# Self-attention of a decoder layer: one group of probability transposes moved ahead of a key chunk, PSUM banks and ScalarE's order dealt anew, and identity transposes at the start of TensorE's program

## The chip, the core and the metric

The kernel runs on one core of one Trainium2 chip. The metric is the time of one execution on the device in microseconds (us). A core has five engines that run their own instruction streams and meet at semaphores: TensorE (PE in the profile; its weight loads are PEld), VectorE (DVE), ScalarE (ACT), GpSimd (POOL), and SyncE (SP), which here only issues DMA transfers. TensorE writes into eight PSUM banks; the other engines read them.

## What is computed

A decoder layer over 32 sequences of 64 tokens, 512 wide: causal self-attention with 32 heads, a windowed cross-attention, and a routed feed-forward block, each on a normalised input and with a residual. The change touches the self-attention alone:

```
x = x + attn(layernorm(x))
def attn(x):
    q, k, v = (x @ W.T + b, split into 32 heads of 16)
    scores = einsum('bhqd,bhkd->bhqk', q, k) / 4
    att = softmax(where(causal, scores, -inf))
    out = einsum('bhqk,bhkd->bhqd', att, v)
    return out @ Wo.T + bo
```

## The kernel before

Three phases follow each other in one program: `attention_phase` (to about 300 us of the profile), `window_phase` (to about 565 us) and `expert_phase`. The self-attention is unrolled over eight duos d = 0 to 7 of 256 tokens; a duo has two halves p = 0 and 1 of 128 tokens (two sequences). Weights and activations of the projections are split into a high and a low part, and three products (L119, in `split3`) stand for one product in float32.

One duo on TensorE, for half 0: `scores(d, 0)` (L600 the causal mask, L608 the products); the output projection of the half before; `values(d, 0)`; then three of the four key chunks of the next duo, K0, K1, K2, each twelve matmuls of 128x256; then the four groups of probability transposes `prob_transposes(d, 0, r)` (L619, four transposes each, written P00 to P03); then K3; then `attend(d, 0)` (L633). Half 1 has the same form with the query chunks Q0 to Q3 and the groups P10 to P13.

Around it: VectorE takes the row maxima off the scores (L458, L460, `less_max`), and then the row sums (L466) and their reciprocals (L468). ScalarE takes the exponential (L341, `exp`), and reads the key chunks (L330, `k_out`, two activations each), the query chunks (L336) and the transposed groups (L348, `probT_out`) out of the banks. GpSimd multiplies the probabilities by the reciprocals (L287, `normalise`), after which TensorE may transpose them. Every engine works strictly in the written order.

The units K0, P00 and so on share four PSUM banks (banks 4 to 7 of the chip, numbered 0 to 3 in the table `BANK` at L180). A unit waits until the unit that was in its bank before has been read. In the table before, K0 is in bank 2, K1 in 3, K2 in 0, then P00 in 3, P01 in 2, P02 in 0 (behind K2) and P03 in 3. `AHEAD` says that key and query chunks are made one duo ahead.

The start, before the loop over duos: TensorE waits for step 11 of the constants (the last that GpSimd writes, L272), turns the normalised rows of duo 0 by eight transposes (`x_transposes`, L564), then makes K0 to K3 and Q0 to Q3 of duo 0, and turns the rows of duo 1. The rows come from VectorE (L432, `xln`). ScalarE writes the high part of the turned rows (L319), VectorE the low part (L437) and the low part of the weights (L485), in two halves of each matrix, between those. A key chunk needs both low parts; its first six matmuls need the first half of the key weights, the other six the second half. ScalarE reads K0 to K3, splits the value weights (L325), and then reads Q0 to Q3.

Of the kernel before, what the change touches and what calls it, by code (L numbers as in the profile page):

```python
# [8 lines left out]
P = 128  # L9
# [123 lines left out]
def attention_phase(nc, ctx, sems, psum, consts, x, wqT, bq, wkT, bk, wvT, bv, woT, bo, y, out, spare):  # L133
# [5 lines left out]
    def sem(name):  # L139
# [14 lines left out]
    ident, ident_b, const_step = consts.ident, consts.ident_b, consts.step  # L154
# [22 lines left out]

    score = psum[0:4]

    BANK = {"Y1": 0, "V0": 1, "K0": 2, "K1": 3, "K2": 0, "P00": 3, "P01": 2, "P02": 0, "P03": 3, "K3": 1, "O0": 2,  # L180
            "Q0": 0, "Y0": 3, "V1": 1, "Q1": 2, "Q2": 0, "P10": 2, "P11": 3, "P12": 0, "P13": 2, "Q3": 1, "O1": 3,
            "X0": 1, "X1": 2}
    AHEAD = {"X0": 2, "X1": 2, "Y1": -1}
    AHEAD.update({f"{n}{c}": 1 for n in "KQ" for c in range(4)})
    work = Banks(nc, sems, "a_work", psum[4:8], BANK, AHEAD, DUOS - 1)

# [129 lines left out]
    def scalar(act, window):  # L316
        def x_hi(m, p):
            work.wait_full(act, f"X{p}", m)
            act.activation(xT[m % 2][0][:, :, p * P:(p + 1) * P], work.tile(f"X{p}")[:].rearrange("p (k t) -> p k t", k=KC),  # L319
                           ACT.Copy).then_inc(xhi_ready, 1)  # L320

        def split_weight(n, h):
            k = slice(h * KC // 2, (h + 1) * KC // 2)
            act.wait_ge(w_loaded[n][h], 16)
            act.activation(w_hl[n][0][:, k, :], w_f[n][:, k, :], ACT.Copy).then_inc(w_hi, 1)  # L325

        def k_out(m, c):
            work.wait_full(act, f"K{c}", m)
            for e in range(2):
                ins = act.activation(kT[m % 2][:, c, e, :], work.tile(f"K{c}")[:, 0:2 * P], ACT.Identity,  # L330
                                     bias=bk_par[:, e, c:c + 1], scale=par_of[:, e:e + 1])
            ins.then_inc(work.freed_sem(f"K{c}"), 1)

        def q_out(m, c):
            work.wait_full(act, f"Q{c}", m)
            act.activation(qT[:, c, :], work.tile(f"Q{c}")[:, 0:2 * P], ACT.Identity,  # L336
                           bias=bq_col[:, c:c + 1], scale=HD ** -0.5).then_inc(work.freed_sem(f"Q{c}"), 1)

        def exp(m, p, r):
            wait(act, score_freed[r], 2 * m + p + 1)  # L340
            act.activation(prob[:, r], prob[:, r], ACT.Exp).then_inc(exp_done, 1)  # L341

        def probT_out(m, p, r):
            u = f"P{p}{r}"
            work.wait_full(act, u, m)
            if m == 0:
                act.wait_ge(w_lo, 4)
            act.activation(probT[:, r], work.tile(u)[:].rearrange("p (g t) -> p g t", g=4), ACT.Copy)\  # L348
               .then_inc(work.freed_sem(u), 1)

        def o_hi(m, p):
            work.wait_full(act, f"O{p}", m)
            act.activation(oT[0][:], work.tile(f"O{p}")[:].rearrange("p (g t) -> p g t", g=4), ACT.Copy)\
               .then_inc(ohi_ready, 1)

        for h in range(2):
            split_weight("k", h)
        for p in range(2):
            x_hi(0, p)
        for h in range(2):  # L360
            split_weight("q", h)
        act.wait_ge(bias_loaded, 32)
        act.wait_ge(par_ready, 1)
        act.activation(bq_col[:], bq_col[:], ACT.Copy, scale=HD ** -0.5).then_inc(bias_scaled, 1)
        for e in range(2):
            act.activation(bk_par[:, e, :], bk_col[:], ACT.Copy, scale=par_of[:, e:e + 1]).then_inc(bias_scaled, 1)
        act.wait_ge(bias_scaled, 3)
        for c in range(4):
            k_out(0, c)
        for h in range(2):  # L370
            split_weight("v", h)
        for c in range(4):
            q_out(0, c)
        for p in range(2):
            x_hi(1, p)
        for h in range(2):
            split_weight("o", h)

        for d in range(DUOS):
            more = d < DUOS - 1  # L380
            if not more:
                window.k_out(0)
                window.q_out(0)
            for r in range(3):
                exp(d, 0, r)
            if more:
                k_out(d + 1, 0)
            exp(d, 0, 3)
            if more:
                for c in range(1, 3):  # L390
                    k_out(d + 1, c)
            for r in range(4):
                probT_out(d, 0, r)
            if more:
                k_out(d + 1, 3)
            o_hi(d, 0)
            if more:
                q_out(d + 1, 0)
            else:
                window.apply_norm(1)  # L400
            for r in range(4):
                exp(d, 1, r)
            if more:
                for c in range(1, 3):
                    q_out(d + 1, c)
            for r in range(4):
                probT_out(d, 1, r)
            if more:
                q_out(d + 1, 3)
            o_hi(d, 1)  # L410
            if d + 2 < DUOS:
                for p in range(2):
                    x_hi(d + 2, p)
            if d == DUOS - 2:
                window.apply_norm(0)
                window.scale_biases()
# [141 lines left out]
    def tensor(pe, window):  # L558
        def x_transposes(m, p):
            u = f"X{p}"  # L560
            wait(pe, xln_ready, 2 * m + p + 1)
            work.wait_free(pe, u, m)
            for c in range(KC):
                ins = pe.transpose(work.tile(u)[:, c * P:(c + 1) * P], xln[:, p, c * P:(c + 1) * P], ident[:])  # L564
            ins.then_inc(work.full_sem(u), 1)

        def transposed(m, name, c, halves=None):

            u = f"{name}{c}"
            if u == "K0":  # L570
                for p in range(2):
                    work.wait_read(pe, f"X{p}", m)
            work.wait_free(pe, u, m)
            w = w_hl[name.lower()]
            half = KC // 2
            for h in range(2):
                if halves is not None:
                    pe.wait_ge(w_lo, halves + h)
                ins = split3(pe, work.tile(u)[:, 0:2 * P], lambda a, k: w[a][:, h * half + k, c * P:(c + 1) * P],
                             lambda b, k: xT[m % 2][b][:, h * half + k, :], half, start=h == 0, stop=h == 1)  # L580
            ins.then_inc(work.full_sem(u), 1)
# [32 lines left out]
        def prob_transposes(m, p, r):  # L614
            u = f"P{p}{r}"
            wait(pe, prob_ready, 8 * m + 4 * p + r + 1)
            work.wait_free(pe, u, m)
            for g in range(GROUPS):
                ins = pe.transpose(work.tile(u)[:, g * P:(g + 1) * P], prob[:, r, 2 * g:2 * g + 2, :], ident[:])  # L619
            ins.then_inc(work.full_sem(u), 1)  # L620
# [23 lines left out]
            split3(pe, work.tile(u)[:], lambda a, k: oT[a][:, k, :],  # L644
                   lambda b, k: w_hl["o"][b][:, k, :], KC).then_inc(work.full_sem(u), 1)

        pe.wait_ge(const_step, 11)
        for p in range(2):
            x_transposes(0, p)
        for name, halves in (("K", 1), ("Q", 3)):  # L650
            for c in range(4):
                transposed(0, name, c, halves)
# [3 lines left out]
        for d in range(DUOS):  # L656
            more = d < DUOS - 1
            if not more:
                window.key(0)
            scores(d, 0)  # L660
            if not more:
                window.query(0)
            if d > 0:
                out_projection(d - 1, 1)
            if not more:
                window.query_read()
            values(d, 0)
            if more:
                for c in range(3):
                    transposed(d + 1, "K", c)  # L670
            for r in range(4):
                prob_transposes(d, 0, r)
            if more:
                transposed(d + 1, "K", 3)
            attend(d, 0)
            scores(d, 1)
            if more:
                transposed(d + 1, "Q", 0)
            out_projection(d, 0)
            values(d, 1)  # L680
            if more:
                for c in range(1, 3):
                    transposed(d + 1, "Q", c)
            else:
                window.scores(0, 0)
            for r in range(4):
                prob_transposes(d, 1, r)
            if more:
                transposed(d + 1, "Q", 3)
            attend(d, 1)  # L690
            if d + 2 < DUOS:
                for p in range(2):
                    x_transposes(d + 2, p)
# [1105 lines left out]
```

## Time and profile before

| | |
|---|---|
| median of three runs | 824.08 us (822.41 to 825.96) |
| the profiled execution | 823.08 us, of which 821.4 us are its span |
| TensorE matmuls busy | 772.1 us, 94% of the span |
| VectorE, ScalarE, GpSimd busy | 62%, 53%, 39% |
| mean granted TensorE clock | 0.985 of full speed |

The span goes from the first to the last instruction. Engines overlap, so shares do not add up. In the rows of single matmuls a duration contains the time through the array; the time that a matmul takes from the stream is the distance between two starts.

### The profile page before, as it was taken

Reading aid. Unit: us, or ns where it says so; the run is one execution under the profiler, and the core shown is the slowest. Engines: PE = TensorE matmul, PEld = TensorE weight load, DVE = VectorE, ACT = ScalarE, POOL = GpSimd, SP = SyncE. Lnnn points to the kernel's source line nnn. Section 1 sums busy time; section 2 is a strip of 40 time slices with the busy share of each in tenths; the row PEclk is TensorE's granted clock in tenths of the full one; section 3 lists DMA queues with packets and bytes.
Section 4 is the critical chain, followed back from the end, with each engine's and each line's share of the span. In section 5 each row is a group of like instructions: output and inputs, shape, how many; then the busy total and the mean of one; then the engine's idle time right before and its main releaser. Section 6 shows DMA issues by size and latency. Waiting matters only on the chain. (4 is left out here: it accounts for less than half of the span.)

```text
span 821.4 us, 30456 instructions
## 1 busy us (share of the span) xinstructions
PE 772.1 (94%) x12874; PEld 649.5 (79%) x12874; DVE 511.3 (62%) x1088; ACT 435.4 (53%) x905; POOL 317.7 (39%) x393
## 2 busy tenths in 40 slices
PE   5899999999999888999999999986999999999996
PEld 5788888888888666777777777754898898898894
DVE  5768877788876965776776776623554354355342
ACT  5645455554554466898888888853432332332330
POOL 3423334433433542262242242214562462462462
PEclk9999999999999998999999999997999999999999
DMA  7111102023101021342422323204120120120110
GB/s 274 61 38 43 54 26 79 3 78 117 53 28 41 27 81 40 132 162 77 115 64 77 115 64 132 88 28 161 58 78 27 51 77 26 51 77 0 51 52 26
DMA packets 31454, 58.07 MB, mean 71 GB/s; under 512 B 3872, under 2 KB 4128, under 8 KB 31392
## 3 DMA queue, kind: packets, MB, share of 16 engines
q1 hardware_dynamic: 31392, 57.18, 21.4%
q8 instruction: 46, 0.75, 0.4%
q14 instruction: 16, 0.13, 0.1%
HBM read 44.59 MB, written 12.58 MB: 70 GB/s over the span
## 5 line engine op out<-in xcount | busy, mean ns | idle before, releaser
L287 POOL TENSOR_TENSOR a_stage<-a_stage,a_rs 128x512 f32<-128x512 f32 x64 | 65.7, 1045 | 106.4 <-DVE a_rs L468 106.2
L1020 DVE TENSOR_REDUCE b_mx<-bank 128x8 f32<-128x384 f32 x128 | 67.8, 550 | 24.2 <-PE bank L1150 24.2
L1492 ACT ACTIVATE c_relu<-bank 128x256 f32<-128x256 f32 x64 | 24.3, 380 | 100.6 <-PE bank L119 100.6
L954 ACT ACTIVATE b_probT<-bank 128x512 f32<-128x512 f32 x128 | 66.4, 605 | 20.4 <-PE bank L1163 20.2
L119 PE MATMUL bank<-c_xT_hi,e_up_hi 128*128 128x256 f32 x256 | 72.3, 283 | 1.5 <-DVE c_xT_lo L1547 1.5
L119 PE MATMUL bank<-c_xT_lo,e_up_hi 128*128 128x256 f32 x256 | 72.1, 282 | 0.0
L119 PE MATMUL bank<-c_xT_hi,e_up_lo 128*128 128x256 f32 x256 | 72.1, 282 | 0.0
L892 POOL TENSOR_TENSOR b_kmask<-b_k_flat,b_place_of 128x1024 f32<-128x1024 f32 x32 | 60.0, 1895 | 31.0 <-PE bank L1150 31.0
L1024 DVE TENSOR_TENSOR b_prob<-bank,b_mx 128x384 f32<-128x384 f32 x128 | 67.4, 548 | 0.0
L341 ACT ACTIVATE a_stage<-a_stage 128x512 f32<-128x512 f32 x64 | 40.3, 630 | 49.3 <-DVE a_stage L460 48.9
L1163 PE MATMUL bank<-ident,b_prob 128*128 128x128 f32 x512 | 63.7, 278 | 0.1
L1163 PEld LDWEIGHTS bank<-ident,b_prob 128*128 128x128 f32 x512 | 57.6, 143 | 5.2 <-issue 5.2
L1437 POOL TENSOR_TENSOR c_hid_lo<-c_hidden,c_hid_hi 128x256 fp32r<-128x256 f32 x64 | 54.4, 863 | 15.3 <-ACT c_hid_hi L1496 15.0
L949 ACT ACTIVATE b_prob<-b_prob 128x384 f32<-128x384 f32 x128 | 58.7, 530 | 0.0
L1182 PEld LDWEIGHTS bank<-b_vaug,b_probT 128*32 128x32 f32 x4096 | 37.9, 109 | 17.8 <-issue 15.9
L119 PEld LDWEIGHTS bank<-c_xT_hi,e_up_hi 128*128 128x128 f32 x256 | 48.9, 191 | 2.2 <-issue 1.9
L119 PE MATMUL bank<-c_down_hi,c_hid_hi 128*128 128x512 f32 x128 | 50.6, 396 | 0.0
L119 PE MATMUL bank<-c_down_lo,c_hid_hi 128*128 128x512 f32 x128 | 50.5, 395 | 0.0
L119 PE MATMUL bank<-c_down_hi,c_hid_lo 128*128 128x512 f32 x128 | 50.5, 395 | 0.0
L941 ACT ACTIVATE b_vaug<-bank 64x256 f32<-64x256 f32 x128 | 49.1, 384 | 1.1
L876 POOL TENSOR_TENSOR b_veps<-b_mv,b_eps 128x1 f32<-128x1 f32 x16 | 3.1, 192 | 120.6 <-DVE b_mv L1013 120.6
L119 PEld LDWEIGHTS bank<-c_xT_lo,e_up_hi 128*128 128x128 f32 x256 | 48.9, 191 | 0.3
(201 smaller groups left out, 2159.8 us busy)
## 6 DMA issues: line engine op xcount, KB each, us to landing
a_xin<-in_x SPq DMA_DIRECT2D x8, 512.0 KB, 4.0
a_xres<-in_x SPq DMA_DIRECT2D x16, 256.0 KB, 3.4
after_attention<-a_yo SPq DMA_DIRECT2D x16, 256.0 KB, 2.0
b_xin<-after_attention SPq DMA_DIRECT2D x16, 256.0 KB, 2.7
b_xres<-after_attention SPq DMA_DIRECT2D x16, 256.0 KB, 3.3
b_cin<-in_ctx SPq DMA_DIRECT2D x16, 256.0 KB, 2.9
b_cin_v<-in_ctx SPq DMA_DIRECT2D x16, 256.0 KB, 2.7
after_window<-b_yo SPq DMA_DIRECT2D x16, 256.0 KB, 2.7
```

Of the source, the lines that this page charges most:

```text
L119: last = pe.matmul(out, lhs(a, c), rhs(b, c), start=start and n == 0, stop=stop and n == len(passes) - 1)
L287: pool.tensor_tensor(prob[:, r], prob[:, r], rs[:, r].unsqueeze(2).to_broadcast([P, GH, SEQ]), ALU.mult).then_inc(prob_ready, 1)
L341: act.activation(prob[:, r], prob[:, r], ACT.Exp).then_inc(exp_done, 1)
L892: ins = pool.tensor_tensor(kmask[:, e:e + 2, PADL:PADL + DIM], k_flat[:].unsqueeze(1).to_broadcast([P, 2, DIM]), place_of[:, e:e + 2].unsq ...
L941: ins = act.activation(vaug[e * KROWS:(e + 1) * KROWS, v * 8 + h * 4:v * 8 + h * 4 + 4, :, e * XHD:(e + 1) * XHD], work.tile(u)[v * KROWS: ...
L949: act.activation(prob[p][:, r, :, 0:KEYS], prob[p][:, r, :, 0:KEYS], ACT.Exp).then_inc(exp_done, 1)
L954: act.activation(probT[:, r], work.tile(u)[:].rearrange("p (g t) -> p g t", t=P), ACT.Copy)\
L1020: dve.tensor_reduce(mx[:, r, :], scores_of(r), AX_X, ALU.max).then_inc(mx_ready, 1)
L1024: dve.tensor_tensor(prob[p][:, r, :, 0:KEYS], scores_of(r), mx[:, r].unsqueeze(2).to_broadcast([P, 2 * HQ, KEYS]), ALU.subtract)\
L1163: ins = pe.transpose(work.tile(u)[:, g * P:(g + 1) * P], prob[p][:, r, 2 * g:2 * g + 2, :], ident[:])
L1182: ins = pe.matmul(work.tile(u)[j * QB:(j + 1) * QB, at:at + VC], probT[:, r, 2 * s + pair, j * QB:(j + 1) * QB], vaug[:, blk, g, :], start ...
L1437: pool.tensor_tensor(hid[1][:, c, :], hidden[:, c % 2, :], hid[0][:, c, :].bitcast(F32), ALU.subtract)\
```

## The change

In TensorE's program the identity matrix is transposed 22 times into a score bank as soon as the identity is written (step 4 of the constants, L259), ahead of the transposes of duo 0's rows, and ten times more behind them. The wait for step 11 moves behind those ten. In each duo but the last, P00 moves from behind K2 to between K1 and K2. P00 to P03 now use banks 2, 3, 2, 0 in place of 3, 2, 0, 3, and O0, the output of `attend(d, 0)`, uses bank 3 in place of 2. ScalarE does all four exponentials before it reads K0, then reads K0, K1, P00, K2, P01 to P03 and K3.

```diff
-    BANK = {"Y1": 0, "V0": 1, "K0": 2, "K1": 3, "K2": 0, "P00": 3, "P01": 2, "P02": 0, "P03": 3, "K3": 1, "O0": 2,
+    BANK = {"Y1": 0, "V0": 1, "K0": 2, "K1": 3, "P00": 2, "K2": 0, "P01": 3, "P02": 2, "P03": 0, "K3": 1, "O0": 3,
...
+        def turn_identity(times):
+            for _ in range(times):
+                pe.transpose(score[3][:, 0:P], ident[:], ident[:])
-        pe.wait_ge(const_step, 11)
+        pe.wait_ge(const_step, 4)
+        turn_identity(22)
         for p in range(2):
             x_transposes(0, p)
+        turn_identity(10)
+        pe.wait_ge(const_step, 11)
```

On TensorE at the start of the program, bank3 is the score bank, and bank5 and bank6 take the turned rows (of before and after the change, as a difference):

```order
+L649 MATMUL bank3<-ident 128x128 x22
 L564 MATMUL bank5<-ident,a_xln 128x128 x4
 L564 MATMUL bank6<-ident,a_xln 128x128 x4
+L649 MATMUL bank3<-ident 128x128 x10
 L119 MATMUL bank6<-a_xT0_hi,a_wk_hi 128x256
 L119 MATMUL bank6<-a_xT0_lo,a_wk_hi 128x256
```

The two blocks of identity transposes stand on either side of the eight transposes of the rows, and nothing else at the start has moved.

On ScalarE in duo 0, as a difference, the exponentials are the rows from a_stage0 to a_stage0, the reads of key chunks those into a_kT1 (bank6 is K0, bank7 K1, bank4 K2, bank5 K3), and the reads of transposed groups those into a_stage1:

```order
-L341 ACTIVATE a_stage0<-a_stage0 128x512 x3
+L341 ACTIVATE a_stage0<-a_stage0 128x512 x4
 L330 ACTIVATE a_kT1<-bank6,a_bk_par,a_par_of 128x256 x2
-L341 ACTIVATE a_stage0<-a_stage0 128x512
 L330 ACTIVATE a_kT1<-bank7,a_bk_par,a_par_of 128x256 x2
+L348 ACTIVATE a_stage1<-bank6 128x512
 L330 ACTIVATE a_kT1<-bank4,a_bk_par,a_par_of 128x256 x2
 L348 ACTIVATE a_stage1<-bank7 128x512
 L348 ACTIVATE a_stage1<-bank6 128x512
 L348 ACTIVATE a_stage1<-bank4 128x512
-L348 ACTIVATE a_stage1<-bank7 128x512
```

The fourth exponential now stands ahead of the read of K0, and the read of the first group ahead of the read of K2. On TensorE the same place reads, as a difference:

```order
 L119 MATMUL bank7<-a_xT1_lo,a_wk_hi 128x256
 L119 MATMUL bank7<-a_xT1_hi,a_wk_lo 128x256
+L619 MATMUL bank6<-ident,a_stage0 128x128 x4
 L119 MATMUL bank4<-a_xT1_hi,a_wk_hi 128x256
 L119 MATMUL bank4<-a_xT1_lo,a_wk_hi 128x256
```

P00 stands between the last matmul of K1 and the first of K2. Between the last matmul of K2 and the group that uses K2's bank (bank4) there stood two groups before, and there stand two now.

## Rows read from the trace of the kernel before

**Rows 1.** Page, part 1: busy us of each engine, share of span, instructions

```profile
PE 772.1 (94%) x12874; PEld 649.5 (79%) x12874; DVE 511.3 (62%) x1088; ACT 435.4 (53%) x905; POOL 317.7 (39%) x393
```

**Rows 2.** Waits of TensorE, first 340 us: total us, times, longest

```profile
PE bank L619 <- ACT a_kT L330: 2.0, 6, 0.3
```

**Rows 3.** Timeline of TensorE at the start: start us, duration us, instruction

```profile
8.04 1.94 PE L564 MATMUL bank<-ident,a_xln 128*128 128x128 f32 x8 [8.04 <-DVE a_xln L432]
11.59 0.55 PE L119 MATMUL bank<-a_xT_hi,a_wk_hi 128*128 128x256 f32 x1 [1.61 <-DVE a_xT_lo L437]
...
15.35 0.34 PE L119 MATMUL bank<-a_xT_hi,a_wk_lo 128*128 128x256 f32 x1
...
26.44 1.07 PE L564 MATMUL bank<-ident,a_xln 128*128 128x128 f32 x8 [0.66 <-ACT a_qT L336]
```

**Rows 4.** Timeline of the other engines at the start

```profile
3.18 0.29 POOL L259 TENSOR_SCALAR_AFFINE_SELECT ident<-ident 128x128 f32<-128x128 f32 x1 [0.17 <-issue]
...
7.34 1.00 DVE L432 TENSOR_SCALAR a_xln<-a_xin,a_mv,a_rstd 128x512 f32<-128x512 f32 x2 [1.17 <-POOL a_rstd L278]
...
8.26 1.22 DVE L485 TENSOR_TENSOR a_wk_lo<-a_stage,a_wk_hi 128x1024 fp32r<-128x1024 f32 x1
...
10.01 0.60 ACT L319 ACTIVATE a_xT_hi<-bank 128x512 fp32r<-128x512 f32 x1 [0.26 <-PE bank L564]
...
10.64 0.69 DVE L437 TENSOR_TENSOR a_xT_lo<-bank,a_xT_hi 128x512 fp32r<-128x512 f32 x1 [0.16 <-ACT a_xT_hi L319]
11.25 1.22 DVE L485 TENSOR_TENSOR a_wk_lo<-a_stage,a_wk_hi 128x1024 fp32r<-128x1024 f32 x1
```

**Rows 5.** Timeline of TensorE in duo 1, around the transposed groups

```profile
71.37 0.28 PE L119 MATMUL bank<-a_xT_hi,a_wk_hi 128*128 128x256 f32 x1
...
72.69 0.28 PE L119 MATMUL bank<-a_xT_hi,a_wk_lo 128*128 128x256 f32 x1
72.81 1.04 PE L619 MATMUL bank<-ident,a_stage 128*128 128x128 f32 x8
74.18 1.11 PE L619 MATMUL bank<-ident,a_stage 128*128 128x128 f32 x8 [0.33 <-ACT a_kT L330]
75.05 0.36 PE L119 MATMUL bank<-a_xT_hi,a_wk_hi 128*128 128x256 f32 x1
75.25 0.28 PE L119 MATMUL bank<-a_xT_lo,a_wk_hi 128*128 128x256 f32 x1
```

**Rows 6.** Timeline of VectorE, ScalarE and GpSimd in duo 1, the same place

```profile
69.01 0.69 DVE L460 TENSOR_TENSOR a_stage<-bank,a_mx 128x512 f32<-128x512 f32 x1
...
70.14 1.02 ACT L330 ACTIVATE a_kT<-bank,a_bk_par,a_par_of 128x256 f32<-128x256 f32 x2 [2.49 <-PE bank L119]
71.05 0.63 ACT L341 ACTIVATE a_stage<-a_stage 128x512 f32<-128x512 f32 x1
71.58 1.02 ACT L330 ACTIVATE a_kT<-bank,a_bk_par,a_par_of 128x256 f32<-128x256 f32 x2
73.02 1.02 ACT L330 ACTIVATE a_kT<-bank,a_bk_par,a_par_of 128x256 f32<-128x256 f32 x2 [0.42 <-PE bank L119]
...
67.89 1.04 POOL L287 TENSOR_TENSOR a_stage<-a_stage,a_rs 128x512 f32<-128x512 f32 x1 [3.52 <-DVE a_rs L468]
```

**Rows 7.** Timeline of TensorE and GpSimd in duo 0, around the transposed groups

```profile
34.66 0.28 PE L119 MATMUL bank<-a_xT_hi,a_wk_hi 128*128 128x256 f32 x1
...
37.12 0.66 PE L619 MATMUL bank<-ident,a_stage 128*128 128x128 f32 x4 [0.86 <-POOL a_stage L287]
...
43.33 1.17 PE L633 MATMUL bank<-a_stage,a_vbd 128*32 128x64 f32 x64
...
36.03 4.04 POOL L287 TENSOR_TENSOR a_stage<-a_stage,a_rs 128x512 f32<-128x512 f32 x4
```

**Rows 8.** Windows: busy us of PE, PEld, DVE, ACT, POOL; granted clock; DMA; GB/s

```profile
39.00:43.00 4.00, 3.80 (x18) 3.40 (x19) 1.74 (x6) 1.61 (x3) 3.09 (x5) 0.57 0.00 0
8.00:12.00 4.00, 2.35 (x10) 2.01 (x11) 3.53 (x5) 2.95 (x5) 0.00 (x0) 1.00 0.75 256
```

More of the change, by code:

```diff
@@ L383, in scalar @@
                 window.q_out(0)
-            for r in range(3):
+            for r in range(4):
                 exp(d, 0, r)
             if more:
-                k_out(d + 1, 0)
-            exp(d, 0, 3)
+                for c in range(2):
+                    k_out(d + 1, c)
+            probT_out(d, 0, 0)
             if more:
-                for c in range(1, 3):
-                    k_out(d + 1, c)
-            for r in range(4):
+                k_out(d + 1, 2)
+            for r in range(1, 4):
                 probT_out(d, 0, r)
@@ L668, in tensor @@
             if more:
-                for c in range(3):
+                for c in range(2):
                     transposed(d + 1, "K", c)
-            for r in range(4):
+            prob_transposes(d, 0, 0)
+            if more:
+                transposed(d + 1, "K", 2)
+            for r in range(1, 4):
                 prob_transposes(d, 0, r)
```

## The prediction, made before the changed kernel had run

> **What bounds the kernel now.** I read the page's busy times first, then the waits of TensorE, then three stretches of the timeline. TensorE is busy for 94% of the span and no other engine for more than 62% [rows 1], so a change pays where it shortens TensorE's own stream or a pause in it. Three places matter. At the start TensorE does nothing until 8.04 us, pauses again for 1.61 us, and then runs its first 18 key matmuls at half pace: 17 starts from 11.59 to 15.35 us are 0.22 us apart, against 1.44 / 12 = 0.12 us for a key chunk in duo 1 [rows 3, 5]. That is the lower of the two levels of the clock (1.2 and 2.4 GHz), although the window from 8 to 12 us is shown with a granted clock of 1.00 [rows 8]; at the start I go by the starts, not by that column. In duos 1 to 6 the same pause returns six times: the group P02, in the bank of K2, waits until ScalarE has read K2 [rows 2, 5]. In duo 0 TensorE waits for GpSimd's normalised probabilities, and afterwards the clock falls [rows 7, 8]. Everything else of the span is untouched.
>
> **The identity transposes.** The identity is finished at 3.18 + 0.29 = 3.47 us [rows 4]. Eight transposes at the start took 1.94 us with the last one's way through the array; the pace comes out at about 0.21 us at the low level, and at 0.11 us at the high one (seven steps in 1.04 less 0.28, duo 1) [rows 3, 5]. So 22 of them last 4.6 us if the clock stays low, to 8.2 us. Before, the clock rose 3.8 us after the key matmuls had begun without a break, at 15.35 us. If it rises as soon here, at 7.3 us, about 18 turns are done by then and the last four take 0.4 us: the block ends at 7.8 us, ahead of the rows, which let TensorE start at 8.04 [rows 3]. The turns then cost nothing, and the eight real transposes run at 0.11 us.
>
> What is late next is a chain through three engines. VectorE is done with the first half of the low weights at 9.4 us; the turned rows are read by ScalarE some 0.8 us earlier than its 10.01 us, so at about 9.2 to 9.8 [rows 4]. VectorE's two low parts then run back to back from 9.4 and end near 10.7, in place of 10.64 + 0.69 = 11.33. TensorE follows 0.26 us behind, as now (11.59 less 11.33): K0 starts at 10.95, which is 0.64 us earlier. The ten further turns (1.1 us, from 9.1 us) end at 10.2 and are covered by this wait; without that cover they would cost their 1.1 us.
>
> K0 cannot use all of that. Its second six matmuls need the second half of the low key weights, 1.22 us on VectorE behind the low parts [rows 4]: ready at 11.9, used at 12.0, so TensorE waits about 0.35 us. From there 42 matmuls of K0 to K3 at 0.12 us end at 17.05 us. Before, the eighteenth started at 15.35 and 31 more steps of 0.12 us lead to about 19.1. **Gain 2.0 us.** ScalarE's reads of the chunks, its split of the value weights and the reads of the query chunks follow the chunks in a row, and move by the same 2.0 us; so does the start of duo 1's transposes, from 26.44 to 24.4 [rows 3]. From there on TensorE's stream is what ends the span, so the gain is kept. Its bounds: none at all, if the clock stays low until K0 is under way and the 22 turns overrun the rows by 0.2 us; nothing beyond 2.1, since VectorE's chain is already the limit.
>
> The Trainium skill, page "TensorE: Matmul & The Clock Gate", section "Part 1: The HAM clock gate", says that the point at which the clock rises is not tied to the kernel's start and differs from run to run, and that the ramp is under 1% of a typical kernel's span. By that sentence the 7.3 us above may be early or late by some of the 22 turns; the sum would range over the same bounds, 0 to 2.1 us.
>
> **P00 ahead of K2, duos 1 to 6.** The pause looks as if it should go, and by my reading it does not. Before, K2's last matmul starts at 72.69, ScalarE reads K2 from 73.02 to 74.04, and the group in K2's bank starts at 74.18, 1.49 us after that matmul [rows 5, 6]. Two groups stand between (72.81 to about 73.68), which leaves TensorE standing for 0.50 us. Afterwards P00 is gone from there, but P01 and P02 stand between, and the group behind K2's read is now P03. It is still two groups of 0.44 us against 1.49 us: the same 0.50 us. ScalarE is no later: it is free when K2 is full in both orders. Nothing gained.
>
> Two small costs come on top. P00 now needs bank 2, that of K0, so it waits for ScalarE's read of K0, and the fourth exponential stands ahead of that. VectorE's last subtraction ends at 69.70; the exponential takes 0.53 us of ScalarE's stream (71.05 to 71.58), so to 70.26; K0's read of 1.02 us ends at 71.28 [rows 6]. With the 0.14 us seen between read and matmul P00 starts at 71.42, against 71.37 when K1 is done [rows 5]: 0.05 us. GpSimd's first group is ready at 68.93, long before [rows 6]. And each turn from transposes to key matmuls costs 0.20 in place of 0.12 us for the first step (75.05 to 75.25, part of which the row of 0.36 us shows) [rows 5]; there is one more such turn: 0.08 us. Neither is absorbed, since K2 and with it its read move too. **Cost 6 x 0.13 = 0.8 us.** Bounds: 6 x 0.50 = 3.0 us gained if the pause does go, and 6 x 0.5 = 3 us lost if P00's wait is as long as P02's was. I take 0.8, which is worked out on the same duo. The earlier fourth exponential frees VectorE's last row sum by 0.4 us, on which nothing waits, as GpSimd is still busy with the groups before.
>
> **Duo 0.** Here P00 is ready only at 37.07 us by GpSimd [rows 7]. TensorE now reaches it behind K1 at 34.66 and not behind K2, so it stands for 2.46 us at one stretch; K2's 1.5 us then fill the waits for P01 and P02. P03, behind K2's read, starts near 40.4 us, K3 near 40.9, and `attend` at 42.45, in place of 43.33: 0.9 us gained, if the clock stays up. Before, it fell behind a pause of 0.86 us and the slow arrival of the other groups, one each 1.01 us for 0.44 us of work: the granted clock is 0.57 on average over 39 to 43 us, which is 3.4 us at the low level [rows 7, 8]. The new pause is longer, so I expect a fall again, and now with K2 or K3 under it: such a fall costs up to half of 3.4 us, 1.7. Bounds: 0.9 us gained, 0.8 us lost. I take **nothing**, the middle. These times are those before the shift of 2.0 us, which moves all alike.
>
> **The sum.** 823.08 - 2.0 + 0.8 + 0 = 821.9 us for an execution like the profiled one (821.4 us of span and 1.7 around it). The median of the runs shown is 1.0 us above it, so I forecast 824.08 - 1.2 = 822.9 us. The bank and order of O0, and duo 7, which has no key chunks, change nothing that waits.
>
> **The rivals.** *The pause behind K2 goes.* If ScalarE's read of K2 is hidden in the new order, six times 0.50 us come off, and duo 0 gives its 0.9: 824.08 - 2.0 - 3.0 + 0.8 - 0.9 = 819.0 us, faster by 0.6%. For it: the order and the banks were both dealt anew, and the waits named are of this place [rows 2]. Against it: the count of two groups between K2 and its bank's next user. *The start gives nothing.* The turned identity is mostly zeros, and no row shows that such work raises the clock; then VectorE's chain keeps its times, TensorE overruns by 0.2 us, and the time is 824.08 + 0.2 + 0.8 = 825.1 us. *Slower.* The read of K0 stands behind the fourth exponential, which waits for VectorE's fourth subtraction, and in all seven duos TensorE now waits behind it with K2, K3 and all else queued. There is 0.05 us less than none to spare, so every 0.1 us by which that subtraction slips costs 0.7 us in all. From a slip of 0.8 us on, the time is above 824.08 - 2.0 + 0.8 + 5.6 = 828.5 us, slower by 0.5%. Against it: VectorE's work up to that subtraction has no wait in duo 1, and nothing ahead of it was changed.
>
> **Chances.** The forecast with duo 0 and the start anywhere in their bounds, 0.74; the pause goes, 0.08; the start gives nothing, 0.13; slower by the read of K0, 0.05. The likeliest case runs from 824.08 - 2.1 - 0.9 + 0.8 = 821.9 less 1 us of scatter to 825; the second rival lies inside. The range of 820.0 to 825.6 us leaves out the first and the last rival and some scatter: the runs of before alone span 3.5 us, or 0.4%. A measurement of this kernel can tell about 0.5%, 4.1 us, from no change. Faster by more than that 0.09, within it 0.86, slower 0.05.
>
> **What would show it.** In the profile of the changed kernel: the first row's transposes near 8.04 us and eight of them within 1.1 us; K0 near 10.95 us with all key matmuls 0.12 us apart and a pause of some 0.35 us after the sixth; duo 1's row transposes near 24.4 us. In duos 1 to 6 a wait of the L619 group for L330 of about 0.33 us, now just ahead of K3, still six times; if it is gone, my count was wrong. A wait of P00 above 0.2 us in each duo would make it the last rival. In duo 0 one pause of about 2.5 us, and the clock behind it. Each of duos 1 to 6 should be longer by 0.1 us, not shorter by 0.5. The forecast is wrong if the median is outside the range, or if the start and the loop miss in opposite directions.

## The result and the profile after

| | before | after |
|---|---|---|
| median of 20 runs | 824.02 us (819.76 to 830.05) | 820.30 us (814.30 to 824.54) |
| profiled execution, its span | 823.08, 821.4 us | 820.41, 818.7 us |
| mean granted TensorE clock in it | 0.985 | 0.981 |

The ratio of the times is 0.9945, with a 95% interval of 0.9922 to 0.9968: 4.5 us faster (2.6 to 6.4), where 1.2 were forecast. The median lies inside the forecast's range, near its lower end; that the change would be hidden in the scatter was wrong. The page's first row, against [rows 1]:

```profile
PE 778.1 (95%) x12906; PEld 656.7 (80%) x12906; DVE 509.9 (62%) x1088; ACT 436.0 (53%) x905; POOL 316.9 (39%) x393
```

TensorE is busier by 6.0 us and the span is shorter by 2.7. The 32 added matmuls and their weight loads are the only difference in the counts. The timeline of TensorE at the start, against [rows 3]:

```profile
3.53 4.95 PE L649 MATMUL bank<-ident 128*128 128x128 f32 x22 [3.53 <-POOL ident L259]
8.27 1.68 PE L564 MATMUL bank<-ident,a_xln 128*128 128x128 f32 x8
...
11.58 0.36 PE L119 MATMUL bank<-a_xT_hi,a_wk_hi 128*128 128x256 f32 x1 [0.53 <-DVE a_xT_lo L437]
11.77 0.28 PE L119 MATMUL bank<-a_xT_lo,a_wk_hi 128*128 128x256 f32 x1
...
24.95 1.07 PE L564 MATMUL bank<-ident,a_xln 128*128 128x128 f32 x8 [0.66 <-ACT a_qT L336]
```

All 22 identity transposes (the turns) go at the low pace, and the last ends 0.23 us after the rows are there (8.27 us, where TensorE could start at 8.04 before); the eight transposes still begin slowly. So K0 starts where it did. But its matmuls now stand 0.12 us apart where they stood 0.22 apart, and duo 1's rows are turned 1.49 us earlier. Duo 1 around the groups, against [rows 5]:

```profile
70.08 0.63 PE L619 MATMUL bank<-ident,a_stage 128*128 128x128 f32 x4
70.46 0.36 PE L119 MATMUL bank<-a_xT_hi,a_wk_hi 128*128 128x256 f32 x1
...
71.98 1.03 PE L619 MATMUL bank<-ident,a_stage 128*128 128x128 f32 x8
73.34 0.63 PE L619 MATMUL bank<-ident,a_stage 128*128 128x128 f32 x4 [0.33 <-ACT a_kT L330]
```

P00 stands ahead of K2 without a wait, and the pause behind K2 is there as before, now ahead of P03: 1.36 us from the start of the two groups to that of the last, where [rows 5] have 1.37. The waits of TensorE in the first 340 us, against [rows 2], show it six times again:

```profile
PE bank L619 <- POOL a_stage L287: 5.3, 7, 2.2
PE bank L649 <- POOL ident L259: 3.5, 1, 3.5
PE bank L619 <- ACT a_kT L330: 2.0, 6, 0.3
```

The first row holds duo 0's new single pause of 2.2 us. The clock falls there as it did before (window of the changed kernel in duo 0, columns as in [rows 8]):

```profile
36.00:40.00 4.00, 4.00 (x25) 4.00 (x24) 3.22 (x10) 2.34 (x6) 3.06 (x5) 0.61 0.01 2
```

Piece by piece, with TensorE's row transposes (L564) as marks between the duos:

| us | before | after |
|---|---|---|
| start of duo 1's row transposes | 26.44 | 24.95 |
| duo 0 | 33.94 | 34.08 |
| duo 1 | 33.31 | 33.34 |
| duo 2 | 34.33 | 34.41 |
| duo 3 | 35.11 | 33.37 |
| duos 4, 5 | 33.33, 33.32 | 33.35, 33.36 |

What the prediction priced adds up to about the -1.2 us that it forecast: -1.5 at the start, +0.1 in duo 0, some 0.03 us per duo. That is partly luck, as the start gave 0.5 us less than forecast and the order cost some 0.6 us less. The largest item is one that it never looked at: 1.74 us in duo 3. The timeline of the kernel before has a pause there in the middle of the score products (L608), which wait for nothing that the profile shows:

```profile
129.41 1.16 PE L608 MATMUL bank<-a_kT,a_qT 32*64 32x128 f32 x58
131.92 0.44 PE L608 MATMUL bank<-a_kT,a_qT 32*64 32x128 f32 x6 [1.35 <-issue]
```

In the changed kernel the 64 products run in one piece:

```profile
128.17 1.21 PE L608 MATMUL bank<-a_kT,a_qT 32*64 32x128 f32 x64
```

Nothing in the diff touches those products, except that 63 instructions more stand ahead of them in the program (30519 in place of 30456 in all).

### The profile page after: what moved, and what is told of

The parts are those of the page before. It is cut to its first block and busy times, and to the rows that moved or that the text cites. A ratio compares the mean times of both kernels' runs of the same rounds, so it can differ in the third digit from the quotient of the medians.

```text
span 818.7 us, 30519 instructions
## 1 busy us (share of the span) xinstructions
PE 778.1 (95%) x12906; PEld 656.7 (80%) x12906; DVE 509.9 (62%) x1088; ACT 436.0 (53%) x905; POOL 316.9 (39%) x393
## 5 line engine op out<-in xcount | busy, mean ns | idle before, releaser
L119 PEld LDWEIGHTS bank<-c_xT_hi,e_up_lo 128*128 128x128 f32 x256 | 49.0, 191 | 0.0
```

Of the source, the lines that this page charges most:

```text
L119: last = pe.matmul(out, lhs(a, c), rhs(b, c), start=start and n == 0, stop=stop and n == len(passes) - 1)
```

## How the runs were compared

Executions of one kernel scatter by 3 to 12 us, and some two thirds of that variance goes with the mean granted clock of the execution: over 303 executions, within each kernel, 0.01 less clock goes with 7.3 us more (correlation -0.83; the table was made with 7.2, which moves no entry by more than 0.1). Beside each ratio I therefore give the difference of the means **at equal granted clock**, by that slope, with about 95% bounds. The turns and the added products write a bank that is overwritten before anything reads it. The correction also takes out what a pause costs by lowering the clock, so the raw ratio stands beside it; where the two tell different stories, as for e7, the text says so. Where a single number is named below it is this one.

| run | edit against before | ratio (95%) | us at equal clock |
|---|---|---|---|
| e3 | the change | 0.992 (0.989 to 0.995) | -5.7 ± 0.8 |
| e1 | the turns alone | 0.991 (0.988 to 0.994) | -7.6 ± 1.0 |
| e2 | order, banks, ScalarE alone | 1.001 (0.998 to 1.004) | +0.8 ± 0.8 |
| e4 | the change, P03 in bank 1, K3 in bank 0 | 0.993 (0.990 to 0.996) | -6.6 ± 1.0 |
| e5 | 32 tiny products at the start | 0.993 (0.990 to 0.996) | -5.4 ± 1.3 |
| e6 | 4 long products at the start | 0.990 (0.985 to 0.994) | -7.5 ± 0.8 |
| e7 | e4 with the start's chunks re-ordered | 0.992 (0.988 to 0.995) | -9.5 ± 1.2 |
| e8 | 4 tiny products | 0.998 (0.996 to 1.000) | -1.5 ± 0.9 |
| e9 | 96 tiny products | 1.007 (1.004 to 1.009) | +2.5 ± 1.0 |
| e10 | 32 tiny products in duo 7 | 0.999 (0.997 to 1.001) | -0.5 ± 1.0 |
| e11 | 32 tiny products in the expert phase | 1.001 (0.999 to 1.003) | +0.7 ± 1.0 |
| e12 | the change with long products for turns | 0.995 (0.992 to 0.997) | -4.2 ± 1.1 |
| e13 | e7 with long products for turns | 0.989 (0.985 to 0.992) | -9.2 ± 1.3 |
| e14 | before, row loads issued later | 0.996 (0.993 to 0.999) | -2.9 ± 1.1 |

## Experiment group 1: which part pays

e1 has only the turns and the moved wait, e2 only the loop's new order, banks and ScalarE's order, e3 is the changed kernel again, and e4 takes the pause behind K2 away:

```
e4, against the changed kernel:
-    BANK = {... "P03": 0, "K3": 1, ...
+    BANK = {... "P03": 1, "K3": 0, ...
```

> The start's part alone: 22 identity transposes ahead of the rows, ten behind them, the wait for step 11 behind those; order, banks and ScalarE as before. Theory A (the whole gain is made before duo 1's row transposes, by earlier and faster key matmuls): ratio about 0.9955 to 0.998, that is 1.5 to 3.5 us less than before, and duo 1's row transposes start near 24.9 us, where before they start at 26.44. Theory B (the order in the loop gives most of the 4 us): ratio 0.998 to 1.000. In duo 0 the three waits for GpSimd (0.86, 0.34, 0.34 us) stay in both.

> The loop's part alone: P00 ahead of K2, banks and ScalarE's order as in the change; the start as before. Theory A: ratio 1.000 within 0.2%, each of duos 1 to 6 longer by 0.03 to 0.05 us, duo 0 longer by 0.15 us or shorter, by where the clock falls, and the pause of 1.35 us in the score products of duo 3 (L608, put down to issue) either gone or not, as it belongs to neither part. Theory B: ratio 0.995 to 0.998, with that pause gone here and still there with the turns alone.

> The changed kernel itself, beside its two parts on one chip. Theory A: like the turns alone within 0.2%, 0.995 to 0.998. Theory B: like the order alone. For the start: the block of 22 turns lasts 4.95 us in the first profile, with duo 1's row transposes at 24.95 us; if the rise of the clock moves against the kernel's start from run to run, that block lasts 4.2 to 4.95 us here and those transposes start between 24.4 and 24.95.

> The changed kernel with the banks of P03 and K3 exchanged (P03 in 1, K3 in 0). P03 then no longer waits for the read of K2 but for VectorE's read of the values, which ends earlier, and K3 waits for the read of K2 0.44 us later. If the pause behind K2 is what its bank costs: the six waits of 0.33 us of L619 for L330 go, each of duos 1 to 6 is shorter by 0.45 us, 2.7 us in all, ratio to before 0.991 to 0.994. If TensorE is held by ScalarE's order and not by the bank: no change against the changed kernel.

The turns alone give 7.6 us, over three times what the start can hold: K0 to duo 1's row transposes is all that they can shorten. Neither theory allowed for that (1.5 to 3.5 us, or up to 1.6), and e3's 0.992 lies outside both as well. The order costs 0.8 ± 0.8. In the profile of e1 the clock rises earlier than in the changed kernel, with the same 22 turns ahead (eight transposes in 1.05 us, not 1.68):

```profile
3.53 4.93 PE L649 MATMUL bank<-ident 128*128 128x128 f32 x22 [3.53 <-POOL ident L259]
8.27 1.05 PE L564 MATMUL bank<-ident,a_xln 128*128 128x128 f32 x8
9.16 1.26 PE L649 MATMUL bank<-ident 128*128 128x128 f32 x10
11.11 0.35 PE L119 MATMUL bank<-a_xT_hi,a_wk_hi 128*128 128x256 f32 x1 [0.69 <-DVE a_xT_lo L437]
```

e4's timeline of duo 1 shows the pause gone; the three groups behind K2 run in one piece, and K3 comes 1.28 us after their start:

```profile
72.58 1.47 PE L619 MATMUL bank<-ident,a_stage 128*128 128x128 f32 x12
73.86 0.39 PE L119 MATMUL bank<-a_xT_hi,a_wk_hi 128*128 128x256 f32 x1
```

An undisturbed duo lasts 32.90 us in e4, 33.35 in the changed kernel and 33.32 in the kernel before. So the bank of K2 is the cause of the pause, and it is worth 0.45 us a duo. At e4's start two chunks of duo 0 wait 1.11 us each for reads by ScalarE, since the banks follow each other differently there; duo 1's row transposes start at 26.91 us and not at 24.95. The first of the two (timeline of e4):

```profile
17.45 0.39 PE L119 MATMUL bank<-a_xT_hi,a_wk_hi 128*128 128x256 f32 x1 [1.11 <-ACT a_kT L330]
```

## Experiment group 2: the work of the turns, or their place in the program

e5 has as many added matmuls as e1, but they do next to nothing: products of one column, called tiny below. e6 does the opposite: four products of 512 columns, busy as long as the turns, but only 15 instructions more. e7 mends e4's start.

```
e5, against the kernel before, behind the wait for step 11:
+        for _ in range(32):
+            pe.matmul(score[3][0:32, 0:1], ident_b[0:32, 0:32], ident_b[0:32, 0:1], ...)
e6, in place of the 22 and the 10 turns, three times and once:
+            pe.matmul(score[3][:], ident[:], ident[:].unsqueeze(1).to_broadcast([P, 4, P]), ...)
e7, against e4, TensorE at the start:
-        K0 K1 K2 K3 Q0 Q1 Q2 Q3
+        K0 K1 K2 Q1 K3 Q3 Q0 Q2
```

> The kernel before with 32 products of one column (32x32 by 32x1, bf16, on the 16-bit identity) behind the wait for step 11 and ahead of the rows: as many instructions as the 32 identity transposes add (64 with the weight loads), under 2 us of time inside the first wait, and too little work to raise the clock. Theory C (TensorE's later pauses put down to issue depend on where its instructions lie in the stream, and the 64 added ones moved them to cheaper places): ratio 0.993 to 0.996, with the pauses above 0.5 us in the window phase near 308 (L1150), 530 (L1182) and 540 us (L1163) as in every run with the turns, and not near 306, 316, 526 and 535. Theory A (all is made by the clock at the start): ratio 1.000 within 0.2% and duo 1's row transposes at 26.4 us.

> The kernel before with the start kept busy by few instructions: three float32 products of the identity with 512 columns ahead of the rows, one behind them, the wait for step 11 behind that. Eight instructions in place of 64; the length of the block is open, some 5 us by the pace of the transposes. Theory A: ratio as with the turns alone, 0.990 to 0.994, duo 1's row transposes at 24.5 to 25 us. Theory C: the start gains its 1.5 to 2 us and no more, ratio 0.9975 to 0.9985, with the window phase's pauses where the kernel before has them, within a few us.

> The changed kernel with P03 in bank 1 and K3 in bank 0, and the start in the order K0, K1, K2, Q1, K3, Q3, Q0, Q2 (ScalarE alike, with the split of the value weights between the reads), so that the exchange of banks costs nothing there. Each of duos 1 to 6 lasts 32.9 us in place of 33.35 and the two waits of 1.11 us at the start are gone, with duo 1's row transposes near 24.2 us: 3 us less than the changed kernel, ratio to before 0.986 to 0.990.

In e5's timeline the clock is as late as in the kernel before: eight transposes in 1.97 us (before: 1.94), and K0 at the same time. Duo 1's row transposes start at 26.57 us, 0.13 later than before (in two further executions of e5, group 4, at 27.41 and 27.35).

```profile
6.01 1.00 PE L649 MATMUL bank<-ident_b 32*32 32x1 bf16 x32 [6.01 <-POOL ident_b L272]
7.96 1.97 PE L564 MATMUL bank<-ident,a_xln 128*128 128x128 f32 x8 [0.94 <-DVE a_xln L432]
11.55 0.55 PE L119 MATMUL bank<-a_xT_hi,a_wk_hi 128*128 128x256 f32 x1 [1.62 <-DVE a_xT_lo L437]
```

And yet it is 5.4 us faster than the kernel before. That share of e1's 7.6 us is not warming. The rest, 2.2 us (± 1.6), fits what the warm start gives in e1's profile, where duo 1's row transposes start at 24.48 us, 1.96 earlier than before; the forecast had 2.0. With e2's +0.8 the three make -6.8, and e3 measures -5.7 ± 0.8. e6 keeps the engine as busy as the turns do (timeline of e6), warms it as well and is level with e1, with 15 instructions in place of 63:

```profile
3.53 5.35 PE L649 MATMUL bank<-ident 128*128 128x512 f32 x6 [3.53 <-POOL ident L259]
8.72 1.04 PE L564 MATMUL bank<-ident,a_xln 128*128 128x128 f32 x8
```

That alone could mean that the count does not matter. The next runs vary it. e7's duos last 32.89 to 32.91 us where nothing disturbs them, and its row transposes of duo 1 start at 23.94 us, as expected. At equal clock it is 3.8 us below e3, but its raw ratio of 0.992 missed the expected 0.986 to 0.990.

## Experiment group 3: how many instructions, and where

> The kernel before with four products of one column at the start (eight instructions with the weight loads, as many as the long products add), which do nothing for the clock. All differences here are means at the same granted clock. Theory C (places in the stream): 4 to 6 us less than before, like the 32 tiny products (5.4 us less). If only a shift of dozens of instructions matters, or the long products gained more at the start: less than 1.5 us.

> The kernel before with 96 products of one column at the start (192 instructions). They take 2.5 to 6 us, of which 2 us are covered by the wait for the rows. Theory C with a place that matters and not the presence of anything: the time may lie anywhere from 7 us less to 3 us more, and differs from that of the 32 (5.4 us less) by more than 2 us. If the presence of early work on TensorE is what counts, in whatever number: 3 to 6 us less than before.

> The kernel before with the 32 products of one column in duo 7, ahead of P00 and inside its wait of 0.70 us for GpSimd: what lies behind is shifted by 64 instructions (the window and expert phases and the end of the attention), what lies ahead is not. Theory C with the cost in the window phase's loop: 4 to 6 us less than before. With the cost in the attention's unrolled stream: within 1 us of before.

> The kernel before with the 32 products of one column at the start of the expert phase, inside its wait of 6.4 us for the rows: only the expert phase is shifted. Theory C with the cost in the expert phase's loop: 4 to 6 us less than before; with the cost ahead of it: within 1 us.

The edits are e5's with 4 or 96 products, or with 32 put ahead of duo 7's transposed groups or at the head of `expert_phase`. Seven instructions more (e8) give 1.5 us, where 4 to 6 were expected; 63 give 5.4; 191 (e9) cost 2.5, or 5.4 by the raw means. Of e9's cost 1.6 us are the start itself (duo 1's row transposes at 28.02 us), but no gain like e5's is left beside it. So it is not a benefit of doing something early. In e10, 64 more instructions behind the first seven duos, and in e11, 127 more at the head of the expert phase (its products are float32 and are recorded twice), change nothing that can be told. What matters is where the unrolled duos 0 to 6 lie in the program. In e9's profile, the slowest of its twelve executions, duo 2 has a pause of 2.43 us inside the score products:

```profile
100.14 1.19 PE L608 MATMUL bank<-a_kT,a_qT 32*64 32x128 f32 x62
103.76 0.68 PE L608 MATMUL bank<-a_kT,a_qT 32*64 32x128 f32 x2 [2.43 <-issue]
```

The window behind it is at the low level of the clock:

```profile
104.00:108.00 4.00, 4.00 (x11) 2.90 (x11) 2.12 (x5) 1.26 (x2) 1.04 (x1) 0.50 0.01 4
```

## Experiment group 4: does a pause belong to the program or to the execution

Four more profiled executions: the kernel before and e5, twice each. The first profile of e5 was the slowest of its twelve executions (825.96 us).

> The kernel before, one more profiled execution. If the pauses put down to issue carry the difference: their sum (those above 0.5 us) is near the 9.2 us of the first profile, some 3 to 5 us above that of the kernel with 32 tiny products, and the greater part of that lies before 300 us. If they don't: the sums of both kernels overlap.

> The kernel with 32 tiny products at the start, one more profiled execution; its first was the slowest of its twelve, with 9.7 us of these pauses. If they carry the difference: the sum is 3 to 6 us here, and the time 4 to 6 us below the kernel before at the same clock. If not: as in the first profile.

> The kernel before again, as in the look ahead of this one: sum of the pauses 8 to 11 us if they carry the difference.

> The kernel with 32 tiny products again: sum of the pauses 3 to 6 us if they carry the difference.

| duos 1 to 5, us | 1 | 2 | 3 | 4 | 5 |
|---|---|---|---|---|---|
| before | 33.31 | 34.33 | 35.11 | 33.33 | 33.32 |
| look_before_1 | 34.63 | 34.14 | 35.11 | 33.32 | 33.32 |
| look_before_2 | 33.32 | 37.80 | 35.15 | 33.32 | 33.31 |
| e5 | 33.32 | 33.31 | 38.17 | 33.38 | 33.32 |
| look_tiny_1 | 33.32 | 33.32 | 36.79 | 33.49 | 33.31 |
| look_tiny_2 | 33.32 | 33.32 | 33.31 | 33.37 | 33.32 |

Both. A place is given by the program (duo 3 lasts 35.11 to 35.15 us in all three executions of the kernel before, and duo 2 is never clean there, always in e5's), but whether and how long it pauses also changes from one execution to the next. Counted as TensorE's idle gaps above 0.5 us for "issue", the three executions of the kernel before have 7.8, 7.6 and 6.3 us in all and those of e5 7.6, 5.3 and 4.1. Only 2.1 to 3.3 us of the former lie ahead of 300 us, not the greater part as expected. Look_before_2 shows a pause whole, first in its timeline:

```profile
95.64 0.68 PE L608 MATMUL bank<-a_kT,a_qT 32*64 32x128 f32 x29
98.20 1.54 PE L608 MATMUL bank<-a_kT,a_qT 32*64 32x128 f32 x35 [1.88 <-issue]
```

The same place in windows of 1 us, the last column being GB/s and the third from the end the granted clock:

```profile
95.00:96.00 1.00, 1.00 (x43) 0.61 (x48) 0.99 (x2) 1.00 (x2) 0.00 (x0) 1.00 1.10 420
96.00:97.00 1.00, 0.32 (x23) 0.09 (x7) 0.89 (x2) 0.04 (x1) 0.00 (x0) 1.00 0.90 338
97.00:98.00 1.00, 0.00 (x0) 0.00 (x0) 0.00 (x0) 0.00 (x0) 0.00 (x0) 1.00 0.10 33
98.00:99.00 1.00, 0.80 (x32) 0.80 (x33) 0.00 (x0) 0.00 (x0) 0.00 (x0) 0.56 0.02 8
```

Just ahead of it the DMA engines are full, with 420 GB/s. It is the same in duo 3 of the profiled kernel before (windows of 1 us), where the pause begins at 130.57 us:

```profile
129.00:130.00 1.00, 1.00 (x58) 0.73 (x62) 1.00 (x3) 0.80 (x2) 0.00 (x0) 1.00 1.07 406
130.00:131.00 1.00, 0.56 (x34) 0.32 (x24) 1.00 (x3) 0.00 (x0) 0.00 (x0) 1.00 0.18 57
```

The transfer is the load of a later duo's rows (L239, 512 KB), which SyncE issued at 125.53 us, and the score products beside and behind it are where TensorE goes through the most instructions: 58 matmuls and 62 weight loads in that microsecond.

## Experiment group 5: the row load, and long products in place of turns

e14 is the kernel before with that load issued later in each duo; TensorE's program is not touched. e12 and e13 are the changed kernel and e7 with e6's long products for the turns.

```
e14, SyncE, against the kernel before:
-            if d + 3 < DUOS:
-                wait(sp, xln_ready, 2 * d + 6)
-                sp.dma_start(xin[:], x_d[d + 3]).then_inc(x_loaded, 16)
...  (behind the first store in each turn of SyncE's loop but the first)
+                if d + 2 < DUOS:
+                    wait(sp, xln_ready, 2 * d + 4)
+                    sp.dma_start(xin[:], x_d[d + 2]).then_inc(x_loaded, 16)
```

> The changed kernel with three and one long float32 products of the identity in place of 22 and ten transposes: the same clock at the start, eight instructions added in place of 64. At the same granted clock the kernel before with long products was 7.5 us below before, and the order costs 0.8: 6.7 us less than before if parts add up. If four tiny products (1.5 us less) and the start (2.2) are all that the eight instructions can give, and the order costs 0.8: 2.9 us less.

> The version with banks and start dealt anew, with long products in place of the transposes. With transposes it was 9.5 us below before at the same clock. If eight instructions do as well as 64: 9 to 11 us less. If the 64 matter: 5 to 6 us less.

> The kernel before, with the load of the rows of duo d + 3 (L239, 512 KB) issued one duo half later, behind the store of Y1 instead of ahead of the store of Y0: it then runs beside the value and key products, near 68 us in duo 1, and not beside the score products at 61 to 63. TensorE's program is the same to the last instruction. If the pauses come from instructions that arrive late behind that load: no pause above 0.5 us in L608 before 250 us, every one of duos 1 to 6 within 0.2 us of 33.32, and at the same clock 3 to 6 us less than before. If the place in the stream alone decides: duo 3 lasts 35.1 us as in every profile of the kernel before, and the time is within 1 us.

In e14 one such load is issued by SyncE at 102.64 us (timeline of e14):

```profile
102.64 0.45 SPq L239 DMA_DIRECT2D a_xin<-in_x  x1
```

It runs under key chunks and transposed groups, 303 GB/s beside only 19 matmuls in 2 us (window of e14):

```profile
104.00:106.00 2.00, 2.00 (x19) 2.00 (x18) 1.43 (x4) 2.00 (x5) 2.00 (x2) 1.00 0.93 303
```

No score product of e14 has a pause above 0.5 us. Duo 3's 64 products run through (timeline of e14):

```profile
129.12 1.21 PE L608 MATMUL bank<-a_kT,a_qT 32*64 32x128 f32 x64
```

The queues are all but empty ahead of them, at 4 GB/s (window of e14):

```profile
126.00:130.00 4.00, 4.00 (x154) 3.38 (x157) 1.52 (x3) 2.14 (x4) 1.96 (x5) 1.00 0.02 4
```

Duo 3 lasts 33.33 us there, against 35.11, and the kernel gains 2.9 ± 1.1 us without one instruction of TensorE changed (3 to 6 were expected, and all of duos 1 to 6 undisturbed, which duo 2 is not). So the pause in duo 3 needs the load beside the score products.

The traces also hold what stands between load and pause. Part 3 of the page of the kernel before has a DMA queue of the kind "instruction":

```profile
q8 instruction: 46, 0.75, 0.4%
```

Its packets are blocks of 16384 bytes, and from the first to the 35th TensorE goes through 256 instructions per block on average: they are TensorE's instructions being fetched. In the 20 profiles there are 96 pauses of TensorE above 0.5 us for "issue", and every one of them ends 1.2 to 1.6 us after such a block has landed. The twelfth block is the one of duo 3. Its start and the others' are read from the packets recorded in the trace (us). "The instruction" is the one at which the block starts when nothing is in its way: the 3029th recorded one of TensorE in the kernel before and e14, the 3014th in the changed kernel and e5.

| | TensorE at the instruction | load issued | block from | pause in duo 3 |
|---|---|---|---|---|
| before | 127.34 | 125.53 | 129.56 | 1.35 |
| look_before_1 | 128.71 | 126.89 | 130.88 | 1.35 |
| look_before_2 | 131.38 | 129.56 | 133.66 | 1.38 |
| e14 | 127.05 | none near | 127.06 | none |
| changed | 124.55 | 124.21 | 124.56 | none |
| look_tiny_2 | 124.49 | 124.18 | 124.51 | none |
| e5 | 124.99 | 124.68 | 128.77 | 1.93 |
| look_tiny_1 | 124.56 | 124.24 | 128.70 | 2.20 |

In e14, in the changed kernel's profile and in look_tiny_2 the block starts within 0.02 us of that instruction. In the others it comes 2.2 to 4.1 us later, near the end of the load's packets (e5's fill the queues from about 126.7 to 129.4 us), and TensorE pauses. In the layout of before the instruction stands 1.8 us behind the load's issue, and the block is late in all six executions of it. With 63 instructions more the instruction stands 0.3 us behind the issue, and the block is late in five executions (e1, e3 and e4 are like e5) and prompt in two. So the program gives the place, and with so little between the two, which comes first differs from one execution to the next. A late block need not cost anything: the sixteenth, in duo 4, starts 175 instructions later in before than in e14, with no pause in either.

e13, at -9.2, is level with e7 at -9.5. e12, at -4.2 between its two expectations of -6.7 and -2.9, is 1.5 us (± 1.3) worse than e3: 15 added instructions were good in e6 and are less so in the changed order, so gains by place do not simply add up.

## Why the prediction was wrong

**"Everything else of the span is untouched", and "From there on TensorE's stream is what ends the span, so the gain is kept".** This step failed. The stream itself pauses for "issue" at places that depend on how many instructions stand ahead, and 63 were put ahead of everything. The sum lacked this term, which is worth -5.4 us by e5, more than all its other terms. In duo 3 the trace shows it whole: TensorE waits for a block of its own instructions that is fetched behind a row load, and moving the program by 63 instructions moves the fetch ahead of the load in some executions. Duo 3's pause of 1.35 us stood in the trace of the kernel before, and I looked only at duos 0 and 1.

**The start, -2.0.** Near in size (-2.2 ± 1.6 by e1 less e5; -1.5 in the profile of the change, -1.96 in e1's), and partly wrong in its steps. The clock had not risen by 7.3 us but near 9.6 in the profiled execution (starts are 0.21 us apart until 9.55, then 0.13 and 0.11), the turns overran by 0.23 us, and K0 gained nothing (11.58 for 11.59, not 10.95). The gain came from the pace of the key matmuls alone. The forecast's sentence from the Trainium skill (page "TensorE: Matmul & The Clock Gate", section "Part 1: The HAM clock gate") was that the rise is not tied to the kernel's start. The traces agree as far as they go: behind 22 like turns the eight transposes take 1.68 us in one execution and 1.05 in e1's, and K0 starts at 11.58 or 11.11. The rival that turned identities raise no clock is refuted by the same rows.

**P00 ahead of K2, +0.8.** The mechanism is right: the pause is still there six times, as the count of two groups said. The size agrees with +0.8 ± 0.8 by e2, but partly by luck. In the traces the order costs 0.03 to 0.05 us per duo and not 0.13, as P00 follows K1 without a wait, so duos 1 to 6 carry 0.2 to 0.3 us. Some 0.25 us more lie in duo 0 of e2, 32.98 us where kernels of the old order without a fall of the clock have 32.73.

**Duo 0, nothing.** +0.14 in the profiles, with a pause of 2.2 us (forecast 2.5) and the clock falling behind it. Whether it falls changes with the execution, in either order: duo 0 lasted 32.98, 34.03 and 32.72 us in e2 to e4, and 33.94 us in before but 32.73 in e10, whose duo 0 is the same. So "nothing", the middle between bounds, was not a term that one profile could test.

**The rivals.** The pause going was wrong for this change and near in its price of 0.50 us: e4 makes it go and gains 0.45 us a duo. The read of K0 never delayed P00.

**What stays open.** e14 gives 2.9 us of what e5 gives with 5.4. The profiles show about 2 us of e5's in duos 1 to 5: their excess over an undisturbed duo adds up to 4.8 us on average in six executions laid out like the kernel before (before, look_before_1 and look_before_2, e2, e10, e11), and to 2.6 in eight shifted by 63 (after, e1, e3 to e5, e7, look_tiny_1 and look_tiny_2). Single executions range from 2.8 to 8.1 and from 0.1 to 5.0 us, so even this difference is hardly clear of scatter, and where the other 3 us lie they do not settle. The window phase also has such pauses, behind instruction blocks like the others, and no run took them away. The longest of the kernel before (timeline):

```profile
315.90 0.31 PE L1182 MATMUL bank<-b_vaug,b_probT 128*32 128x18 f32 x7 [2.33 <-issue]
```

The longest of the changed kernel there (timeline):

```profile
529.77 0.31 PE L1193 MATMUL bank<-b_vaug,b_probT 128*32 128x18 f32 x13 [1.97 <-issue]
```

And duo 2 of e14 still lasts 1.17 us too long, by losses of about 0.55 us in the score products of each half. The second has a gap of 0.30 us at 112.60 us, while the DMA engines are idle (112 to 114 us, 0 GB/s), so a full queue is not the only way to such a loss. It too ends 1.45 us after an instruction block has landed.

## What to carry to other kernels

When an edit adds or removes instructions in a long unrolled program, run a control that adds as many instructions which do nothing, or the edit gets the credit for a shift. Look through the whole timeline for pauses released by "issue", not only at the places that the edit touches, and see whether a block of the instruction queue landed just ahead of their end. Keep large loads away from the stretches in which small matmuls are issued fastest, and from the fetch just ahead of them: a load of 512 KB ahead of one block cost 1.35 us in duo 3. To remove a wait on a bank, count what stands between its last write and its next user: dealing P03 and K3 other banks, with the start mended for it (e7), is the fastest order that was tried by the comparison at equal clock (-9.5 ± 1.2); its median is 818.0 us, and e13 has 817.0 with long products. By the raw ratios e7, at 0.992, is not told apart from e1, e3, e4 and e6.

## What I had not expected of the hardware

The scatter between executions of one kernel goes mostly with the clock: 7.3 us per 0.01 of its mean, where 1% of the span is 8.2 us. Pauses of 1.88 and 2.43 us inside the score products (look_before_2, e9) were each followed by a stretch at 0.56 and 0.50 of the clock, so such a pause can be paid twice. It need not be: behind pauses of 1.84, 1.91 and 2.20 us in e3, e4 and look_tiny_1 the clock stayed at 1.00. The fetches of TensorE's instructions share the DMA engines with the kernel's loads, and one behind a load of 512 KB came up to 4.1 us late. The granted-clock column shows 1.00 at the start of the program while matmuls go at half pace. And a product of 512 float32 columns is recorded as two matmuls (three products give x6), so 4 of them add 15 instructions in all.
